# First part's opening: tile 0 is normed, routed and given its slots ahead of all other work; GpSimd clears the pads; fills are issued two per token tile

**Profile.** One profiled execution on the slowest core, in us unless ns is written; L12 is line 12 of the kernel. 1 busy time (PEld: TensorE's weight loads), 2 busy tenths in 40 slices (PEclk: granted clock), 3 DMA queues, 4 the chain that ended last, 5 costly groups with the idle time before them and its releaser, 6 DMA issues. The chain is left out here.

```text
span 1953.5 us, 36566 instructions
## 1 busy us (share of the span) xinstructions
PE 1692.1 (87%) x12528; PEld 1377.5 (71%) x12528; DVE 1508.7 (77%) x4380; ACT 1071.6 (55%) x1939; POOL 969.0 (50%) x1010
## 2 busy tenths in 40 slices
PE   4357799994999999999999999999999857899990
PEld 2246578773788877877877788787788745677770
DVE  7767698764787888888888888888887636788874
ACT  2235577763556556565565655656556424677770
POOL 4867611115554465556546546555653324666661
PEclk9998999997999999999999999999999967999995
DMA  7554577641000010001001001000100005577657
GB/s 250 184 213 162 178 270 264 240 174 24 10 11 8 9 20 18 12 18 20 14 13 24 17 10 20 18 13 18 20 15 7 12 12 187 203 231 248 236 177 271
DMA packets 90513, 188.16 MB, mean 96 GB/s; under 512 B 14893, under 2 KB 52442, under 8 KB 79322
## 3 DMA queue, kind: packets, MB, share of 16 engines
q1 hardware_dynamic: 43434, 126.93, 19.1%
q0 software_dynamic: 33840, 46.17, 8.9%
q10 hardware_dynamic: 13056, 12.72, 1.9%
HBM read 131.08 MB, written 54.69 MB: 95 GB/s over the span
## 5 line engine op out<-in xcount | busy, mean ns | idle before, releaser
L569 ACT ACTIVATE f_hid<-f_up_ps,f_w 128x512 f32<-128x512 f32 x312 | 213.0, 687 | 169.4 <-PE f_up_ps L433 127.1
L1652 POOL TENSOR_TENSOR at_sc<-at_sc 128x512 f32<-128x512 f32 x128 | 199.6, 1560 | 152.1 <-DVE at_qk L1748 147.5
L1756 DVE TENSOR_TENSOR at_sc<-at_s_ps,mask 128x384 f32<-128x384 f32 x512 | 251.3, 548 | 0.2 <-PE at_s_ps L1377 0.2
L1748 DVE SCALAR_TENSOR_TENSOR at_qk<-at_exps,at_relus 128x512 f32<-128x512 f32 x256 | 173.5, 688 | 100.9 <-ACT at_relus L1554 94.7
L974 DVE TENSOR_TENSOR f_hid_lo<-f_hid,f_hid_hi 128x512 fp32r<-128x512 f32 x312 | 209.5, 688 | 14.9 <-ACT f_hid_hi L576 5.7
L2064 POOL DMA_INDIRECT x<-finished_rows,slot x120 | 197.0, 1642 | 32.5 <-issue 29.2
L690 POOL DMA_INDIRECT expert_rows<-f_rows_out,f_dest x156 | 165.8, 1063 | 92.4 <-DVE f_rows_out L1002 55.8
L1618 ACT ACTIVATE raw<-at_num_ps 128x512 f32<-128x512 f32 x128 | 76.1, 595 | 231.7 <-PE at_num_ps L1414 207.7
L672 POOL DMA_INDIRECT sent_rows<-f_xn,slot x144 | 149.3, 1037 | 73.2 <-issue 40.6
L1374 PE MATMUL at_s_ps<-at_qk 64*128 64x256 f32 x1024 | 170.8, 410 | 6.2 <-DVE at_sc L1756 6.0
L1553 ACT ACTIVATE at_exps<-at_proj_ps 128x512 f32<-128x512 f32 x253 | 152.4, 602 | 37.9 <-PE at_proj_ps L1352 30.0
(11 more groups left out here) (349 smaller groups left out, 4702.8 us busy)
## 6 DMA issues: line engine op xcount, KB each, us to landing
f_w<-split_weights SPq DMA_DIRECT2D x78, 1028.0 KB
f_got<-sent_rows SPq DMA_DIRECT2D x78, 264.0 KB, 4.4
finished_rows<-f_rows_out POOLq DMA_DIRECT2D x39, 256.0 KB, 2.7
split_weights<-f_split SPq DMA_DIRECT2D x8, 1024.0 KB
sent_rows<-f_pads ACTq DMA_DIRECT2D x16, 264.0 KB
x<-in_L_attn_x SPq DMA_DIRECT2D x16, 256.0 KB, 3.9
raw<-in_L_ffn_we SPq DMA_DIRECT2D x16, 256.0 KB
out_x<-x ACTq DMA_DIRECT2D x16, 256.0 KB, 4.5
```

Source lines behind the costliest of these rows:

```text
L569: A(hid[:, c, :], up_bank(n)[:, :], ACT.Silu, bias=w[:, i % RING_W, 4 * HID + c:4 * HID + c + 1].bitcast(FP32)).then_inc(s_silu, 1)
L1652: g.tensor_tensor(sc[:, n % RING_SC, :, 3, :], sc[:, n % RING_SC, :, 1, :], sc[:, n % RING_SC, :, 2, :], ALU.add).then_inc(s_sum, 1)
L1748: stt(full, exps[:, p % 2, :], 1.0, relus[:, p % 2, :], ALU.min, ALU.add).then_inc(s_phi, 1)
L1756: last = tt(flat(sc[:, (n // 2) % RING_SC, 2 * (n % 2) + half, 0:3, :]), s_ps[2 * (n % 2) + half][:, 0:3 * P], flat(mask[:, :, :]), ALU.mult)
```

**Starting point.**

| what | value |
|---|---|
| device time, median of 3 runs | 1908.73 us (1906.04 to 1909.79) |
| profiled execution, its own time (span, with the profiler on) | 1953.5 us |
| PE, DVE busy over the span | 87%, 77% |
| ACT, POOL busy over the span | 55%, 50% |
| DMA, mean over the span | 96 GB/s |

**Computes.**

```python
def ffn(x):                                    # 8 experts, 2 per token
    logits = silu(x @ rw1 + rb1) @ rw2 + rb2
    _, idx = top_k(logits, 2)
    w = softmax(where(mask_of(idx), logits, -inf), axis=1)
    h = silu(einsum('nd,edh->enh', x, we1) + be1[:, None, :])
    eo = einsum('enh,ehd->end', h, we2) + be2[:, None, :]
    return x + einsum('ne,end->nd', w, eo)

x = x + 0.5 * ffn(layernorm(x))
x = x + attention(layernorm(x))
x = x + 0.5 * ffn(layernorm(x))
```

**Patch.** In the first part, DVE's steps before the loop are put in another order: the split of the router's weights, then the norm of tile 0, then the transposed bias columns, then the statistics of tiles 1 and 2. Step 0 of the loop becomes a function of its own, `first_token_tile`, which routes tile 0 and at once places it; step 1 then places nothing. PE and ACT place tile 0 in step 0 as well, in a PSUM bank of its own. GpSimd clears the pads in two halves, which DVE did; DVE writes the last columns of the pads at the end of step 0. ACT issues the eight fills of the regions in steps 1 to 4, two in each, where it issued all eight before tile 0. GpSimd takes the inverse deviation of tile 3 between the scatters of tile 0, after the first two, and not ahead of them.

```diff
--- before.py
+++ after.py
@@ -168,6 +168,9 @@
         x_ps = hidden_ps = up_ps[3]
         logit_ps, place_ps, count_ps = up_ps[3][:, 0:TQ * E], up_ps[3][:, P:P + TQ * E], up_ps[3][:, 2 * P:2 * P + E]
 
+        def place_bank(t):
+            return up_ps[0][:, 0:TQ * E] if loads and t == start else place_ps
+
         if loads:
             x_in_s = [sem(f"x_in{i}") for i in range(RING_X)]
             rw_in, rows_in, rows_t, rows_ready = sem("rw_in"), sem("rows_in"), sem("rows_t"), sem("rows_ready")
@@ -175,7 +178,7 @@
             split_out = [sem(f"split_out{i}") for i in range(2)]
             w_hi, w_lo, zeroed, cols_out, later_in = sem("w_hi"), sem("w_lo"), sem("zeroed"), sem("cols_out"), sem("later_in")
             biases_ready = sem("biases_ready")
-            s_pads, s_ended = sem("pads"), sem("ended")
+            s_pads, s_padded, s_ended = sem("pads"), sem("padded"), sem("ended")
             s_rw_hi, s_rw_lo = sem("rw_hi"), sem("rw_lo")
         s_stats, s_mv, s_rstd, s_xn, s_xnT, s_xhi, s_xlo = (
             sem("stats"), sem("mv"), sem("rstd"), sem("xn"), sem("xnT"), sem("xhi"), sem("xlo"))
@@ -382,11 +385,11 @@
 
                 pe.wait_ge(s_route, 7 * order(t) + 6)
                 b = t % 2
-                mm(place_ps[:, :], k.before[:, :], flat(takes[:, b, :, :]), start=True, stop=False)
+                mm(place_bank(t)[:, :], k.before[:, :], flat(takes[:, b, :, :]), start=True, stop=False)
                 for q in range(1, TQ):
-                    mm(place_ps[:, q * E:TQ * E], k.every[:, :], flat(takes[:, b, 0:TQ - q, :]), start=False, stop=False,
+                    mm(place_bank(t)[:, q * E:TQ * E], k.every[:, :], flat(takes[:, b, 0:TQ - q, :]), start=False, stop=False,
                        skip_group_check=True)
-                mm(place_ps[:, :], k.every[:, :], k.so_far[:, b, :].unsqueeze(1).broadcast_to([P, TQ, E]),
+                mm(place_bank(t)[:, :], k.every[:, :], k.so_far[:, b, :].unsqueeze(1).broadcast_to([P, TQ, E]),
                    start=False, stop=True).then_inc(s_place, 1)
 
             def count(t):
@@ -503,12 +506,14 @@
                     last.then_inc(s_logit, 1)
                 if t > start and t in [b for b, _ in certain] + [T]:
                     count(t)
-                if t > start:
+                if t > (start + 1 if loads else start):
                     count_places(t - 1)
                 if i >= 0:
                     expert_part(i, 1)
                 if t + 1 < T:
                     xn_transpose(t + 1)
+                if loads and t == start:
+                    count_places(start)
                 if i >= 0:
                     expert_part(i, 2)
                 if t + 1 < T:
@@ -535,10 +540,6 @@
             if loads:
                 act.wait_ge(rw_in, 32)
                 A(k.rw1_hi[:, :], rawr[:, :], ACT.Copy).then_inc(s_rw_hi, 1)
-                act.wait_ge(rows_ready, 1)
-                act.wait_ge(s_pads, 3)
-                for i in range(E):
-                    fill(act, i * REGION, i)
             def columns_high(t):
                 act.wait_ge(s_xnT, order(t) + 1)
                 A(xT_hi[:, :], x_ps[:, :], ACT.Copy).then_inc(s_xhi, 1)
@@ -598,6 +599,8 @@
                         got_high(i)
 
             columns_high(start)
+            if loads:
+                act.wait_ge(rows_ready, 1)
             router_silu(start)
             for t in range(start, T + 1):
                 i = t - join
@@ -607,12 +610,14 @@
                 if i >= 0:
                     for m in quarters(i, 0):
                         expert_part(m)
-                if t > start:
+                if t > (start + 1 if loads else start):
                     gate_tanh(t - 1)
                 if i >= 0:
                     expert_part(HC * i + 1 + AHEAD)
                 if t + 1 < T:
                     columns_high(t + 1)
+                if loads and t == start:
+                    gate_tanh(start)
                 if i >= 0:
                     expert_part(HC * i + 2 + AHEAD)
                     expert_part(HC * i + 3 + AHEAD)
@@ -620,6 +625,10 @@
                     router_silu(t + 1)
                 if loads and 0 <= t < E:
                     expert_high(t)
+                if loads and 1 <= t < 5:
+                    act.wait_ge(s_pads, 3)
+                    for n in (2 * t - 2, 2 * t - 1):
+                        fill(act, n * REGION, n)
                 if loads and t == 1 + E:
                     act.wait_ge(s_pads, 4)
                     for n in range(E):
@@ -655,7 +664,11 @@
                             rows_out[:, i % RING_OUT, :, :].rearrange("p q d -> p (q d)")).then_inc(s_back[i % RING_OUT], 16)
 
             inverse_std(start)
+            if loads:
+                g.memset(pads[:, 0:E // 2, :, 0:D], 0.0).then_inc(s_padded, 1)
             inverse_std(start + 1)
+            if loads:
+                g.memset(pads[:, E // 2:E, :, 0:D], 0.0).then_inc(s_padded, 1)
             if start + 2 < T:
                 inverse_std(start + 2)
             if out is not None:
@@ -664,10 +677,12 @@
                        allow_small_or_imprecise_dtypes=True).then_inc(s_unused, 1)
                 g.memset(done_rows[:, 0:EARLY], 0.0).then_inc(s_unused, 1)
             for t in range(start, T):
-                if t + 3 < T:
+                if t + 3 < T and t > 0:
                     inverse_std(t + 3)
                 pool.wait_ge(s_slot, order(t) + 1)
                 for q in range(TQ):
+                    if t == 0 and q == 1:
+                        inverse_std(3)
                     for j in range(2):
                         g.indirect_dma_start(out=k.sent[:, :],
                                              out_offset=bass.IndirectOffsetOnAxis(slot[:, t * TQ + q, j:j + 1], 0),
@@ -769,7 +784,7 @@
 
             def read_places(t):
                 dve.wait_ge(s_place, order(t) + 1)
-                tt(places[:, :, :], place_ps.rearrange("p (q e) -> p q e", q=TQ),
+                tt(places[:, :, :], place_bank(t).rearrange("p (q e) -> p q e", q=TQ),
                    k.region_starts[:, :].unsqueeze(1).broadcast_to([P, TQ, E]), ALU.add).then_inc(s_pl, 1)
 
             def find_slots(t):
@@ -795,20 +810,27 @@
                 for minus in minus_early:
                     v.memset(minus[:, E:E + 1], 0.0)
                 v.memset(counts[:, E:E + 1], float(REGION))
-                v.memset(pads[:, :, :, 0:D], 0.0).then_inc(s_pads, 1)
-                v.memset(pads[:, :, :, FIRST:REC], -1.0).then_inc(s_pads, 1)
-                if loads:
-                    dve.wait_ge(zeroed, k.n_zeroed)
+
+            def router_low_weights():
+                dve.wait_ge(s_rw_hi, 1)
+                tt(k.rw1_lo[:, :], rawr[:, :], k.rw1_hi[:, :].bitcast(FP32), ALU.subtract).then_inc(s_rw_lo, 1)
+
+            def columns():
+                dve.wait_ge(rows_t, 1)
+                v.tensor_copy(k.cols[:, :], out_ps[:, 0:ROWS]).then_inc(rows_ready, 1)
+
+            def bias_columns():
+                v.memset(biases[:, :, HC + 1:8], 0.0).then_inc(biases_ready, 1)
+                dve.wait_ge(rows_ready, 1)
+                v.tensor_copy(biases[:, :, 0:HC], k.cols[:, ROW_BE1:ROW_BE1 + E * HC].rearrange("p (e c) -> p e c", e=E)).then_inc(biases_ready, 1)
+                v.tensor_copy(biases[:, :, HC:HC + 1], k.cols[:, ROW_BE2:ROW_BE2 + E].unsqueeze(2)).then_inc(biases_ready, 1)
+
+            def finish_pads():
+                dve.wait_ge(s_padded, 2)
+                v.memset(pads[:, :, :, FIRST:REC], -1.0).then_inc(s_pads, 2)
+                dve.wait_ge(zeroed, k.n_zeroed)
                 v.tensor_copy(pads[:, :, :, TOKEN], k.spare[:, 0:E, :]).then_inc(s_pads, 1)
-                if loads:
-                    dve.wait_ge(rows_t, 1)
-                    v.tensor_copy(k.cols[:, :], out_ps[:, 0:ROWS]).then_inc(rows_ready, 1)
-                    v.memset(biases[:, :, HC + 1:8], 0.0).then_inc(biases_ready, 1)
-                    dve.wait_ge(rows_ready, 1)
-                    v.tensor_copy(biases[:, :, 0:HC], k.cols[:, ROW_BE1:ROW_BE1 + E * HC].rearrange("p (e c) -> p e c", e=E)).then_inc(biases_ready, 1)
-                    v.tensor_copy(biases[:, :, HC:HC + 1], k.cols[:, ROW_BE2:ROW_BE2 + E].unsqueeze(2)).then_inc(biases_ready, 1)
-                    dve.wait_ge(s_rw_hi, 1)
-                    tt(k.rw1_lo[:, :], rawr[:, :], k.rw1_hi[:, :].bitcast(FP32), ALU.subtract).then_inc(s_rw_lo, 1)
+
             def step(n):
                 dve.wait_ge(s_tab, n)
 
@@ -1036,21 +1058,50 @@
                 v.memset(counts[:, E:E + 1], float(REGION)).then_inc(s_so_far, 1)
             norm_stats(start)
             norm_mean(start)
-            norm_stats(start + 1)
-            normalise(start)
-            if begin == start:
+            if loads:
+                router_low_weights()
+                normalise(start)
+                columns()
+                norm_stats(start + 1)
                 dve.wait_ge(s_so_far, 1)
```

(48 more changed lines are left out.)

**After the run.** About level: a run takes 0.32% less time than it did.

The kernel after takes 1902.09 us (median of 11 runs, 1897.86 to 1906.56); the kernel before, on the same chip, 1908.2 us (1904.86 to 1911.04). The ratio is 0.9968, with a 95% interval of 0.9956 to 0.9980: 6.1 us less, or 3.8 to 8.4 by the interval.

A forecast was written before the change was run, and what follows sets the result against it. DVE's loop was taken to end the opening, up to the first expert tile at 119.79 us; 3.2 + 0.8 = about 4 us off it, carried to the end, gave 1904.7 us, between 1898.5 and 1910.5.

The forecast's parts named there:

- DVE's loop starts 3.2 us sooner: Opening: tile 0's statistics begin about 3.4 us sooner, so DVE's step 1 starts near 23.8 instead of 27.02; counted as 3.2.
- POOL no longer holds DVE's norms up, under 1 us: Opening, DVE's loop: POOL, further ahead with its scatters, stops delaying DVE's norms; worth under 1 us, counted as 0.8.
- POOL's lead is slack: Opening: scatters start some 9 us sooner, but that lead itself gains nothing, since the first rows wait for the weights' stores.
- The way to the other side: Steps 1 to 4: fills meet weight stores and loads, lengthen two steps by 3.5 us each: 1912 us; slower by over 0.2%: 0.15.

The follow-up runs named there:

- second trace of the kernel before: The kernel before, unchanged, traced again because its first trace was 45 us longer than its timed runs; one run, 1904.62 us.

**Why the kernel is faster, and where the prediction was right and wrong.**

The main cause is two edits of the change taken together: tile 0 is normed ahead of the bias columns and of tile 1's statistics, and the eight fills no longer stand ahead of tile 0 in ACT's queue. Before, DVE and ACT were both late for tile 0, and by nearly the same: DVE's norm let PE finish the transposes at 13.97 us, and ACT was done with issuing the fills (5.81 us, from 8.53) at 14.34. With the norm moved up alone the kernel took 1907.06 us against 1906.34 us, no gain; with the fills moved as well it took 1901.43 us (ratio 0.9972), and the whole change measures 0.9968. The fills moved alone were not tried. By the times above they would let ACT start on tile 0 about 0.4 us sooner (an estimate, 14.34 less 13.97), which makes the norm look needed too, but what they would do to later waits isn't known.

Point by point:

- The forecast was 1904.7 us, 4 us less, from 1898.5 to 1910.5; 1902.09 us was measured, 6.1 us less. Direction and range held, and the 4 us lie inside the interval of 3.8 to 8.4.
- "DVE's loop starts 3.2 us sooner" was right in size, partly by luck: the first store of a split expert moved from 27.86 to 24.68. The prediction took tile 0 of x as landed at 5.08 us, which is when SP issued further tiles, and so had tile 0's statistics, and the whole chain behind them, 3.4 us sooner. In the kernel after the statistics began at 3.57, when the load let DVE go, 5.3 us sooner than in a second trace of the kernel before. Of these, 1.2 us were lost in the norm of tile 0, which ran beside GpSimd's clearing of the pads. Another 0.4 us were won on ACT, and 1.35 us lost on it again: the table load for the router's SiLU (1.28 us) ran beside PE's products before, and starts after them now. The change puts a wait (`rows_ready`) directly ahead of this SiLU; with the norm moved up and the fills late, but that wait left in its old place, the load ran beside the products. No run moved the wait alone.
- Its reason had a further hole. The prediction let the whole chain of tile 0 follow its statistics, and spoke of the fills only as a possible loss. It did not look at what ACT does between 8.5 and 14.3. With tile 0's statistics and norm moved up alone, ACT's part of tile 0 still starts at 13.71, and the time does not fall.
- "POOL no longer holds DVE's norms up, under 1 us" was the mis-sized term. In the second trace of the kernel before, DVE waits 6.9 us ahead of the last store for scatters to land (1.78 in step 5 of its loop, 5.10 in step 6); in the kernel after, 2.25. That is 4.6 us of the 7.7 by which the last store moves. POOL's being further ahead, which the prediction gave as the reason, accounts for about 1 us of it: with tile 0 placed a step later these waits are 3.1 us and the last store is 1.0 us later. For the rest the prediction had no term. The first trace of before shows such waits of 0.5 us on scatters and 0.3 us on an inverse deviation only; DVE was slowed there by other waits, and came to its norms late.
- Part of that is given back: from the last store to the first expert tile it is 15.0 us before and 16.4 after, so that 6.3 of the 7.7 us arrive, and the timed 6.1 agree with them. Of the 1.4 us, 1.2 lie between the issue of the first rows' load and PE's start on them (7.2 us before, 8.4 after); why this load takes longer wasn't tried.
- How much of the 6.1 us is the start of the loop and how much the wait of 5.10 us in step 6 stays open. The wait was read from one trace of the kernel before and one with the norm moved up; a fifth buffer of normed rows, which takes it away from the kernel before, moved the first expert tile up by 2.8 us, but the time only by 0.06%, with an interval of 0.18% less to 0.06% more.
- "POOL's lead is slack" was tested for about 2 us of lead only. With tile 0 placed one step later, its first scatter comes 6.4 us later but its last one 2.1 us, because POOL breaks off in the kernel after to wait for tile 3's variance. The first expert tile moves by 0.6 us; the ratio is 0.9977, no change that can be told from 0.9968.
- The clearing of the pads on GpSimd isn't part of the gain: with the pads on DVE again the kernel took 1899.85 us (ratio 0.9959).
- The way to the other side, fills that lengthen steps 1 to 4, did not come: these steps take 9.1 us each after, as they do in the second trace of before. ACT issues the two fills of a step in 0.82 to 0.87 us.

**What to carry to other kernels.**

Where a first tile goes through several engines, look at each engine's queue for what stands ahead of it; here DVE and ACT were late by nearly the same, and clearing DVE's alone gave nothing. Issuing a DMA is work for the engine that issues it: eight issues in a row were 5.8 us of ACT. Follow a gain along the chain to the end: of 5.3 us at the first step 3.2 were left at the first store, because the pads' clearing on another engine and a table load now stood in the way. Before trusting a trace for small waits, compare its span with the timed runs; here a trace 2.3% longer showed waits of 0.5 us for scatters where a second one of the same kernel showed 6.9.

**What the runs showed of the hardware.**

A DVE copy of 128x4 elements took 1.76 us beside a POOL memset of 1.79 us, and 0.17 us without it; with the norm's four operations behind it, it ended 2.4 us after its start at 6.22, where copy and norm take 1.2 us alone. The same copy for tile 1 took 1.75 us beside the second memset, of 1.80 us. The Trainium skill, "SBUF — State Buffer", section "Who interferes with whom", says that copies and tensor-scalar operations in their two-port modes contend with GpSimd for a shared port pair, and that whoever comes first keeps it for the whole instruction; the trace agrees, as the memset starts first (6.15) and the copy ends (7.98) when the memset does (7.94). In which mode the copy ran is not shown.

In the second trace of the kernel before, scatters that POOL issued up to 74.76 were waited for until 80.41, when a store of 1 MB had been issued at 75.34; in the kernel after, with the last scatter at 70.36 and the store at 72.73, the norm started at 72.82 without a wait. That the store held them up is read from the order of these times; no run changed the store alone. A store during the last scatter is not enough for the long wait: with the norm moved up and the fills late, the last scatter ran from 72.26 to 73.66, the store was issued at 73.46, and DVE waited 1.81 us, until 75.24. The Trainium skill, "DMA: Bandwidth & Descriptors", section "Issuing engines are not separate DMA queues", says that transfers of all engines run on the same 16 DMA engines and interleave, which fits. That section of the Trainium skill also says that issuing from several engines saves only the time on the sequencer, usually small beside the transfer; here that time, 5.8 us of ACT's queue, was on the path, and the norm moved up without moving it gained nothing.
